# Ternary weights by two compares on VectorE, and the squared ReLU on ScalarE, in an eight-core attention and BitLinear kernel

## The chip, the cores and the metric

The kernel runs on the 8 cores of one Trainium2 chip. Each core takes one half of one of the four sequences (2048 of 4096 tokens, with 512 more as a halo for the attention window) and all of the weights; no core talks to another. The metric is the device time of the slowest core in microseconds (us).

Each core has five engines with queues of their own: TensorE (PE in the rows; PEld is its weight load), VectorE (DVE), ScalarE (ACT), GpSimd (POOL) and SyncE (SP). In this kernel POOL and SP do hardly more than issue DMAs. A queue is worked off in order, so an instruction that waits holds up all that stand behind it.

## The reference

One layer: sliding-window attention on a layer-normed input, added to it, and then a feed-forward block of two "BitLinear" layers with a squared ReLU between them. Only the second block bears on the change.

```python
def _bitlinear(x, w):
    w_scale = 1.0 / jnp.clip(jnp.mean(jnp.abs(w)), EPS)
    w_q = jnp.clip(jnp.round(w * w_scale), -1.0, 1.0) / w_scale
    x_scale = 127.0 / jnp.clip(jnp.max(jnp.abs(x), axis=-1, keepdims=True), EPS)
    x_q = jnp.clip(jnp.round(x * x_scale), -128.0, 127.0) / x_scale
    return jnp.einsum('bsd,hd->bsh', x_q, w_q)

h = _bitlinear(layernorm(x), w1)        # w1: 8192 x 2048
h = jnp.square(jax.nn.relu(h))
x = x + _bitlinear(h, w2)               # w2: 2048 x 8192
```

The weights become -1, 0 or 1 (times their mean magnitude), the activations integers up to 127 in magnitude, with one scale for each token.

## The kernel before

All engines' instructions are recorded by a helper (`P.emit`, `P.dma`) in the order of the program and replayed per engine. `waits` names semaphores and values; a wait on the current value of a semaphore that stores increment waits for all stores up to then. The helper puts a drain before an instruction that touches what an earlier one of its own engine wrote.

The work comes in phases with a barrier between them: 1b (layer norm, projections, sum of |w1|), 1c (attention, output projection, quantized activations), 2 (first BitLinear and squared ReLU) and 3 (second BitLinear). The change lies in phase 2 (`_ph_2`).

Phase 2 runs 8 groups `g` of 1024 hidden columns, and in each 16 token tiles `tc` of 128: 128 slots, slot = 16 g + tc. Before the first slot the 8 pieces of w1 for group 0 are quantized. In a slot the program emits, in this order:

- in even slots, while g < 7, `w1_piece` for the next group: POOL loads 1 MB of w1 in runs of 512 bytes once all earlier pieces are quantized; VectorE scales it (L953), ScalarE takes two Signs (L956, L960), VectorE adds them into bf16 (L963);
- in slots 0 to 63, `w2_mean_slice`: POOL loads 1 MB of w2 into one of two buffers `w2p`, ScalarE sums its magnitudes (Abs, L889). Slot 64 makes the mean of it (`w2_mean_finish`). In slots 65 to 127, `w2_quant_slice`: POOL loads 1 MB of w2 again, once the store of the slice before has landed; VectorE scales it (L924), ScalarE takes two Signs (L927, L931), VectorE adds them (L933), and SP stores the 0.5 MB to `w2q_hbm`. The 64th slice follows the last slot;
- 32 matmuls into one of two PSUM tiles `ps_f` (L996), once the tile two slots before has been evicted;
- the eviction: VectorE multiplies the PSUM tile by the token's factor into `hy` (L1003), once the matmuls and every earlier store of h are done; VectorE squares its positive part into one of two tiles `ht` (L1007) and takes the maximum per token (L1010); SP stores `ht`, 0.5 MB, to `h_hbm`. In the last group five small VectorE instructions make the scales of phase 3 (`s3col`, `fac3`).

With the Signs, w1 and w2 are held as -2, 0 or 2; the factors `fac2` and `fac3` have a 0.5 for that. Line numbers of DMAs in the profile are those of the helper (L182), so DMAs are told apart by their tensors; L208 and L212 are the helper's wait and drain.

Of the kernel before, what the change touches and what calls it, by code (L numbers as in the profile page):

```python
# [9 lines left out]
AF = mybir.ActivationFunctionType  # L10
ALU = mybir.AluOpType
AX = mybir.AxisListType
# [16 lines left out]
IC_M05, IC_P05, IC_EPS6, IC_EPS5, IC_M30, IC_30, IC_1480 = range(7)  # L29
# [212 lines left out]
def build_program(dev_taps=False, phases=("1a", "1b", "1c", "2p", "2", "3")):  # L242
# [30 lines left out]
    P = Prog(nc)  # L273
    import contextlib
    top = contextlib.ExitStack()
    with top:
# [6 lines left out]
        amax3c = top.enter_context(nc.sbuf_tensor("amax3c", [128, NT], F32))  # L283
        s3col = top.enter_context(nc.sbuf_tensor("s3col", [128, NT], F32))
        fac2 = top.enter_context(nc.sbuf_tensor("fac2", [128, NT], F32))
        fac3 = top.enter_context(nc.sbuf_tensor("fac3", [128, NT], F32))
# [3 lines left out]
        w2inv = top.enter_context(nc.sbuf_tensor("w2inv", [128, 1], F32))  # L290
# [7 lines left out]
        def phase_reset():  # L298
# [3 lines left out]
        cc_ = lambda i: consts[:, i:i + 1]  # L302
# [5 lines left out]
               waits=[("init_ld", init_done)])  # L308
# [542 lines left out]
        def _ph_2():  # L851
            NGRP = 8
            GH = HID // NGRP
            with contextlib.ExitStack() as ph:
# [6 lines left out]
                hy = A32.take(GH)  # L861
                ht = [A32.take(GH) for i in range(2)]
                w2p = [A32.take(DM) for i in range(2)]
                w2a = A16.take(DM)
                w2b = A16.take(DM)
                w2v = [A16.take(DM) for i in range(1)]
                tmp2 = A32.take(2)
                amaxg = A32.take(128)
                ps_f = [ph.enter_context(nc.psum_tensor(f"ps_f{i}", [128, GH], F32)) for i in range(2)]
# [6 lines left out]
                for tc in range(NT):  # L876
# [3 lines left out]
                        waits=([("w1m_done", P.val("w1m_done"))] if tc == 0 else []),  # L880
                        inc="f_fac")
# [33 lines left out]
                def w2_quant_slice(rc):  # L915
                    pb = rc % 2
                    w = [("w2q_st", P.val("w2q_st"))] if rc >= 2 else \
                        [("w2ab_done", P.val("w2ab_done"))]
                    ld = P.dma("gpsimd", w2p[pb][:], w2T[rc * 128:(rc + 1) * 128, :],
                               waits=w, inc="w2_ld2%d" % pb)  # L920
                    wtq = [("w2_ld2%d" % pb, ld), ("w2m_done", P.val("w2m_done"))]
                    if rc >= 2:
                        wtq.append(("w2_sg", 2 * rc - 2))
                    tqd = P.emit("vector", lambda e, pb=pb: e.tensor_scalar(  # L924
                        w2p[pb][:], w2p[pb][:], w2inv[:], None, ALU.mult),
                        waits=wtq, inc="w2_tq")
                    sad = P.emit("scalar", lambda e, pb=pb: e.activation(  # L927
                        w2a[:], w2p[pb][:], AF.Sign, bias=cc_(IC_M05)),
                        waits=[("w2_tq", tqd), ("w2_vq", P.val("w2_vq"))],
                        inc="w2_sg")  # L930
                    sbd = P.emit("scalar", lambda e, pb=pb: e.activation(  # L931
                        w2b[:], w2p[pb][:], AF.Sign, bias=cc_(IC_P05)), inc="w2_sg")
                    vq = P.emit("vector", lambda e: e.tensor_tensor(  # L933
                        w2v[0][:], w2a[:], w2b[:], ALU.add),
                        waits=[("w2_sg", sbd), ("w2q_st", P.val("w2q_st"))],
                        inc="w2_vq")
                    P.dma("sync", w2q_hbm[rc * 128:(rc + 1) * 128, :], w2v[0][:],
                          waits=[("w2_vq", vq)], inc="w2q_st")

# [32 lines left out]
                for g in range(NGRP):  # L972
                    gb = g % 2
                    f_w1q_need = P.val("f_w1q")

                    for tc in range(NT):
                        if tc % 2 == 0 and g + 1 < NGRP:
                            w1_piece(g + 1, tc // 2)
                        slot = g * NT + tc
                        if slot < 64:  # L980
                            w2_mean_slice(slot)
                        elif slot == 64:
                            w2_mean_finish()
                        elif slot - 65 < 64:
                            w2_quant_slice(slot - 65)
                        tb = tc % 2
                        wl = [("f_w1q", f_w1q_need), ("f_xq", f_xq_all)]
                        if P.val("f_ev") >= 2:
                            wl.append(("f_ev", P.val("f_ev") - 1))
                        first = True  # L990
                        for kc in range(16):
                            lhs = xqfm[:, kc * DM + tc * 128: kc * DM + (tc + 1) * 128]
                            for nb in range(2):
                                rhs = w1q[gb][:, kc * GH + nb * 512: kc * GH + (nb + 1) * 512]
                                fmm = P.emit("tensor", lambda e, l=lhs, r=rhs, nb=nb, kc=kc, tb=tb:
                                             e.matmul(ps_f[tb][:, nb * 512:(nb + 1) * 512],  # L996
                                                      l, r, start=(kc == 0), stop=(kc == 15)),
                                             waits=(wl if first else []),
                                             inc=("f_mm" if (kc == 15 and nb == 1) else None))
                                first = False  # L1000
                        wep = [("f_mm", fmm), ("f_fac", f_fac_all)]
                        whst = [("f_hst", P.val("f_hst"))] if P.val("f_hst") > 0 else []
                        yd = P.emit("vector", lambda e, tb=tb, tc=tc: e.tensor_scalar(  # L1003
                            hy[:], ps_f[tb][:], fac2[:, tc:tc + 1], None, ALU.mult),
                            waits=wep + whst, inc="f_ev")
                        hb = tc % 2
                        hd_ = P.emit("vector", lambda e, hb=hb: e.scalar_tensor_tensor(  # L1007
                            ht[hb][:], hy[:], 0.0, hy[:], ALU.max, ALU.mult),
                            inc="f_h")
                        P.emit("vector", lambda e, tc=tc, hb=hb, g=g: e.tensor_reduce(  # L1010
                            amaxg[:, g * NT + tc: g * NT + tc + 1].unsqueeze(2),
                            ht[hb][:, :].unsqueeze(1), AX.X, ALU.max))
                        P.dma("sync", h_hbm[tc * 128:(tc + 1) * 128, g * GH:(g + 1) * GH],
                              ht[hb][:], waits=[("f_h", hd_)], inc="f_hst")
                        if g == NGRP - 1:
                            P.emit("vector", lambda e, tc=tc: e.tensor_reduce(
                                amax3r[:, tc:tc + 1].unsqueeze(2),
                                amaxg.rearrange("p (g t) -> p t g", t=NT)[:, tc:tc + 1, :],
                                AX.X, ALU.max))
                            P.emit("vector", lambda e, tc=tc: e.tensor_scalar(  # L1020
                                amax3c[:, tc:tc + 1], amax3r[:, tc:tc + 1], 1e-5, None, ALU.max))
                            P.emit("vector", lambda e, tc=tc: e.reciprocal(
                                tmp2[:, 1:2], amax3c[:, tc:tc + 1]))
                            P.emit("vector", lambda e, tc=tc: e.tensor_scalar(
                                s3col[:, tc:tc + 1], tmp2[:, 1:2], 127.0, None, ALU.mult))
                            P.emit("vector", lambda e, tc=tc: e.scalar_tensor_tensor(
                                fac3[:, tc:tc + 1], amax3c[:, tc:tc + 1], 0.5 / 127.0,
                                w2m_col[:], ALU.mult, ALU.mult),
                                waits=[("w2m_done", P.val("w2m_done"))], inc="f_s3")
                    P.emit("tensor", lambda e: e.nop(),  # L1030
                           waits=[("f_mm", P.val("f_mm"))], inc="f_mm_g")
                w2_quant_slice(63)
            P.barrier("p2")

# [122 lines left out]
        if "2" in phases:  # L1157
            _ph_2()
# [78 lines left out]
```

How the kernel before makes its waits and increments, by code:

```python
    def then_inc(self, *a, **k):  # L35
        return self
# [168 lines left out]
            def body(eng):  # L205
                for fn, waits, inc, drain_before in self.ops[name]:
                    for s, v in waits:
                        eng.wait_ge(self.sems[s], v)
                    if fn is None:
                        continue
                    if drain_before:
                        eng.drain()
                    ins = fn(eng)
                    if inc is not None:
                        ins.then_inc(self.sems[inc[0]], inc[1])
```

## Time and profile before

| what | value |
|---|---|
| time, median of 2 runs | 6994.72 us (6987.59 to 7001.85) |
| the profiled execution's time | 6961.11 us |
| its span, slowest of 8 cores | 6959.5 us (others from 6912.2) |
| phase 2, first to last slot | about 2890 to 4766 us |

The profile is of one execution, on its slowest core. A page gives busy times by engine, and a trace can be asked for the chain of work that ended last (followed back from the last instruction, each step to what released it), for a timeline of a stretch, for groups of instructions by line and shape, and for what each DMA queue moved. In these views an entry such as `DMA h_hbm<-arena_f` is a store of h, from issue to landing; `q0` is POOL's DMA queue, and `q1` that of SP and ScalarE. An engine's "idle before" is the time in which it waited ahead of an instruction, with what ended the wait. PEclk is the granted TensorE clock as a share of its full speed.

### The profile page before, as it was taken

The numbers are of one execution on the slowest core, as the hardware profiler recorded it, in microseconds if no ns is written. First come the engines' busy times: TensorE is split into PE (matmuls) and PEld (weight loads), VectorE is DVE, ScalarE is ACT, GpSimd is POOL, SyncE is SP. The second block draws the span as 40 slices with busy tenths as digits, with TensorE's granted clock in tenths as the row PEclk, the third lists the DMA queues.
The fourth block names the chain that finished last, engine by engine and source line by source line (L and its number), as shares of the span: only waits on it lengthen the run. The fifth ranks groups of instructions, "written<-read, shape, count | busy, mean of one in ns | idle before, by whom it ended". The sixth has DMA issues, their size and how long they took to land.

```text
span 6959.5 us, 37166 instructions; the slowest of 8 cores (6912.2 to 6959.5 us)
## 1 busy us (share of the span) xinstructions
PE 3202.3 (46%) x12168; PEld 1278.8 (18%) x12168; DVE 2700.0 (39%) x2542; ACT 1311.0 (19%) x1432; POOL 369.0 (5%) x516
## 2 busy tenths in 40 slices
PE   0155252534434342266665555551454745565443
PEld 0022121111111110122222222220221212222111
DVE  2243343453434344233334444444443533433322
ACT  1333231303122120233333333321000000000000
POOL 1000000000000000000000000000000000000000
PEclk9677676877777676688887777775777977877776
DMA  8534424011110104555554444433577677777766
GB/s 195 155 110 116 108 93 103 0 60 31 46 39 30 55 15 80 122 169 169 169 169 142 154 155 156 148 130 131 159 174 162 148 146 163 148 155 166 155 188 198
DMA packets 447711, 872.30 MB, mean 125 GB/s; under 512 B 280608, under 2 KB 301088, under 8 KB 393760
## 3 DMA queue, kind: packets, MB, share of 16 engines
q0 software_dynamic: 81920, 457.21, 26.6%
q1 hardware_dynamic: 232480, 379.16, 17.4%
q10 hardware_dynamic: 133120, 33.56, 3.2%
q8 instruction: 98, 1.61, 0.1%
q14 instruction: 93, 0.76, 0.0%
HBM read 491.29 MB, written 334.50 MB: 119 GB/s over the span
## 4 chain that ended last, share of the span: by engine, by line
DMA 36%; DVE 21%; ACT 10%; PE 9%; ACTq 8%; issue 6%; SPq 5%; DVEq 5%; POOLq 0%; PEldq 0%; POOL 0%
DMA yacc_hbm<-arena_f 13%; DMA h_hbm<-arena_f 5%; ACTq L186 4%; SPq L186 4%; DMA arena_f<-w2T 4%; DVEq L212 4%; ACTq L212 3%; DVE arena_f L1118 3%; DMA arena_f<-x_tm 3%; PE ps_o L777 3%; DMA arena_f<-w1T 3%; DMA arena_f<-h_hbm 2%; DMA w2q_hbm<-arena_bf 2%; ACT arena_bf L927 2%; DMA arena_f<-x_hbm 2%
## 5 line engine op out<-in xcount | busy, mean ns | idle before, releaser
L1106 PE MATMUL ps<-arena_bf 128*128 128x512 bf16 x4096 | 1064.5, 426 | 1101.6 <-DMA arena_bf<-hq_hbm 641.8
L996 PE MATMUL ps_f<-arena_bf 128*128 128x512 bf16 x4096 | 1103.8, 437 | 902.1 <-DVE arena_f L1003 721.7
L1106 PEld LDWEIGHTS ps<-arena_bf 128*128 128x128 bf16 x4096 | 431.7, 107 | 1734.3 <-issue 1369.9
L996 PEld LDWEIGHTS ps_f<-arena_bf 128*128 128x128 bf16 x4096 | 439.3, 109 | 1566.2 <-issue 1227.3
L1118 DVE COPY arena_f<-ps 128x2048 f32<-128x2048 f32 x128 | 293.3, 2291 | 929.8 <-POOLq L1131 525.6
L777 PE MATMUL ps_o<-arena_bf 128*128 128x512 bf16 x1024 | 268.4, 422 | 360.5 <-DVE arena_f L787 339.1
L551 PE MATMUL ps_k<-arena_bf 128*128 128x512 bf16 x320 | 85.2, 427 | 643.9 <-DMA arena_bf<-xn_hbm 636.3
L719 DVE TENSOR_TENSOR arena_f<-arena_f,arena_bf 128x1024 f32<-128x1024 f32 x128 | 156.8, 1225 | 495.0 <-ACT arena_f L713 485.3
L1003 DVE TENSOR_SCALAR arena_f<-ps_f,fac 128x1024 f32<-128x1024 f32 x128 | 163.7, 1279 | 347.1 <-DMA h_hbm<-arena_f 338.0
L956 ACT ACTIVATE arena_bf<-arena_f,consts_sb 128x2048 bf16<-128x2048 f32 x64 | 128.1, 2002 | 843.9 <-DVE arena_f L953 843.9
L182 POOL DMA_DIRECT2D arena_f<-w1T x128 | 109.3, 859 | 3325.2 <-SPq L198 1599.6
L697 PE MATMUL ps_st<-arena_bf 128*128 128x512 bf16 x512 | 158.1, 440 | 263.2 <-DMA arena_bf<-v_hbm 252.4
L551 PE MATMUL ps_q<-arena_bf 128*128 128x512 bf16 x1024 | 238.5, 396 | 55.9 <-ACT arena_bf L566 55.9
L734 PE MATMUL ps_z<-arena_bf,ones_sb 128*128 128x512 bf16 x256 | 116.4, 455 | 319.4 <-ACT arena_bf L726 319.1
L927 ACT ACTIVATE arena_bf<-arena_f,consts_sb 128x2048 bf16<-128x2048 f32 x64 | 128.1, 2001 | 582.6 <-DVE arena_f L924 582.6
L726 ACT ACTIVATE arena_bf<-arena_f,consts_sb 128x1024 bf16<-128x1024 f32 x128 | 158.7, 1240 | 360.5 <-DVE arena_f L719 358.9
L427 DVE TENSOR_TENSOR arena_bf<-arena_bf,arena_f 128x512 bf16<-128x512 bf16 (+1 forms) x36 | 50.5, 1403 | 399.4 <-ACT arena_bf L560 398.0
L777 PEld LDWEIGHTS ps_o<-arena_bf 128*128 128x128 bf16 x1024 | 104.3, 106 | 525.4 <-issue 441.1
L1126 POOL DMA_DIRECT2D yacc_hbm<-arena_f x112 | 110.8, 989 | 1602.5 <-DVE arena_f L1118 1544.5
L317 ACT ACTIVATE arena_f<-arena_f 128x1024 f32<-128x1024 f32 x36 | 38.1, 1057 | 822.6 <-DVE arena_f L787 613.3
L741 PE MATMUL ps_pv<-arena_bf 128*128 128x512 bf16 x512 | 188.7, 456 | 0.0
L933 DVE TENSOR_TENSOR arena_bf<-arena_bf 128x2048 bf16<-128x2048 bf16 x64 | 78.4, 1225 | 272.9 <-ACT arena_bf L931 272.9
(112 smaller groups left out, 3449.1 us busy)
## 6 DMA issues: line engine op xcount, KB each, us to landing
arena_f<-w1T POOLq DMA_DIRECT2D x128, 1024.0 KB, 9.0
arena_f<-w2T POOLq DMA_DIRECT2D x128, 1024.0 KB, 9.8
yacc_hbm<-arena_f POOLq DMA_DIRECT2D x128, 1024.0 KB, 9.1
h_hbm<-arena_f SPq DMA_DIRECT2D x128, 512.0 KB, 3.3
arena_f<-h_hbm SPq DMA_DIRECT2D x128, 512.0 KB, 6.8
arena_f<-x_tm SPq DMA_DIRECT2D x36, 1024.0 KB, 5.8
w2q_hbm<-arena_bf SPq DMA_DIRECT2D x64, 512.0 KB, 2.6
arena_bf<-w2q_hbm POOLq DMA_DIRECT2D x64, 512.0 KB, 11.0
```

The source lines that it names most:

```text
L186: return self.emit(eng, lambda e, o=out, i=in_: e.dma_start_transpose(o, i), waits, inc, 16, nodrain=True)
L212: eng.drain()
L551: e.matmul(o, l, r, start=st_, stop=sp),
L697: e.matmul(ps_st[sb][:, half * GQ:(half + 1) * GQ], l, r, start=(dc == 0), stop=(dc == 1)),
L726: ex = P.emit("scalar", lambda e, ktp=ktp: e.activation(pt_sb[:, 2 * ktp * GQ:(2 * ktp + 2) * GQ], u_s[:], AF.Exp, scale=cc_(IC_30), bias= ...
L741: P.emit("tensor", lambda e, l=lhsv, pvh=pvh, kt=kt: e.matmul(ps_pv[pvh][:], l, pt_sb[:, kt * GQ:(kt + 1) * GQ], start=(kt == 0), stop=(kt ...
L777: e.matmul(ps_o[:], l, r, start=(kc == 0), stop=(kc == 15)),
L927: sad = P.emit("scalar", lambda e, pb=pb: e.activation(w2a[:], w2p[pb][:], AF.Sign, bias=cc_(IC_M05)), waits=[("w2_tq", tqd), ("w2_vq", P. ...
L996: e.matmul(ps_f[tb][:, nb * 512:(nb + 1) * 512], l, r, start=(kc == 0), stop=(kc == 15)),
L1003: yd = P.emit("vector", lambda e, tb=tb, tc=tc: e.tensor_scalar(hy[:], ps_f[tb][:], fac2[:, tc:tc + 1], None, ALU.mult), waits=wep + whst, ...
L1106: e.matmul(ps3[tb][:, nb * 512:(nb + 1) * 512], l, r, start=(kc == 0), stop=(kc == 7)),
L1118: evd = P.emit("vector", lambda e, tb=tb, eb=eb: e.tensor_copy(ev[eb][:], ps3[tb][:]), waits=wev, inc="g_ev")
```

## The change

In `w2_quant_slice` the scaling pass and the two Signs on ScalarE are gone. VectorE compares twice, each time scaling on the way, (w2 times the inverse mean) >= 0.5 and >= -0.5, each into a bf16 tile of ones and zeros, and a third VectorE instruction adds the two and subtracts one. w2 is now held as -1, 0 or 1, and `fac3` loses its factor 0.5. `w1_piece` keeps its Signs.

The eviction moves to ScalarE: a Relu with the token's factor as its scale reads PSUM and writes `hy`, without a wait on the stores of h, and a Square writes `ht`, with that wait. The maximum stays on VectorE and now waits for the Square. The order of emission within a slot stays as it was.

```diff
--- before.py
+++ after.py
@@ -918,22 +918,14 @@
                         [("w2ab_done", P.val("w2ab_done"))]
                     ld = P.dma("gpsimd", w2p[pb][:], w2T[rc * 128:(rc + 1) * 128, :],
                                waits=w, inc="w2_ld2%d" % pb)
-                    wtq = [("w2_ld2%d" % pb, ld), ("w2m_done", P.val("w2m_done"))]
-                    if rc >= 2:
-                        wtq.append(("w2_sg", 2 * rc - 2))
-                    tqd = P.emit("vector", lambda e, pb=pb: e.tensor_scalar(
-                        w2p[pb][:], w2p[pb][:], w2inv[:], None, ALU.mult),
-                        waits=wtq, inc="w2_tq")
-                    sad = P.emit("scalar", lambda e, pb=pb: e.activation(
-                        w2a[:], w2p[pb][:], AF.Sign, bias=cc_(IC_M05)),
-                        waits=[("w2_tq", tqd), ("w2_vq", P.val("w2_vq"))],
-                        inc="w2_sg")
-                    sbd = P.emit("scalar", lambda e, pb=pb: e.activation(
-                        w2b[:], w2p[pb][:], AF.Sign, bias=cc_(IC_P05)), inc="w2_sg")
-                    vq = P.emit("vector", lambda e: e.tensor_tensor(
-                        w2v[0][:], w2a[:], w2b[:], ALU.add),
-                        waits=[("w2_sg", sbd), ("w2q_st", P.val("w2q_st"))],
-                        inc="w2_vq")
+                    P.emit("vector", lambda e, pb=pb: e.tensor_scalar(
+                        w2a[:], w2p[pb][:], w2inv[:], 0.5, ALU.mult, ALU.is_ge),
+                        waits=[("w2_ld2%d" % pb, ld), ("w2m_done", P.val("w2m_done"))])
+                    P.emit("vector", lambda e, pb=pb: e.tensor_scalar(
+                        w2b[:], w2p[pb][:], w2inv[:], -0.5, ALU.mult, ALU.is_ge))
+                    vq = P.emit("vector", lambda e: e.scalar_tensor_tensor(
+                        w2v[0][:], w2a[:], -1.0, w2b[:], ALU.add, ALU.add),
+                        waits=[("w2q_st", P.val("w2q_st"))], inc="w2_vq")
                     P.dma("sync", w2q_hbm[rc * 128:(rc + 1) * 128, :], w2v[0][:],
                           waits=[("w2_vq", vq)], inc="w2q_st")
 
@@ -1000,16 +992,17 @@
                                 first = False
                         wep = [("f_mm", fmm), ("f_fac", f_fac_all)]
                         whst = [("f_hst", P.val("f_hst"))] if P.val("f_hst") > 0 else []
-                        yd = P.emit("vector", lambda e, tb=tb, tc=tc: e.tensor_scalar(
-                            hy[:], ps_f[tb][:], fac2[:, tc:tc + 1], None, ALU.mult),
-                            waits=wep + whst, inc="f_ev")
+                        P.emit("scalar", lambda e, tb=tb, tc=tc: e.activation(
+                            hy[:], ps_f[tb][:], AF.Relu, scale=fac2[:, tc:tc + 1]),
+                            waits=wep, inc="f_ev")
                         hb = tc % 2
-                        hd_ = P.emit("vector", lambda e, hb=hb: e.scalar_tensor_tensor(
-                            ht[hb][:], hy[:], 0.0, hy[:], ALU.max, ALU.mult),
-                            inc="f_h")
+                        hd_ = P.emit("scalar", lambda e, hb=hb: e.activation(
+                            ht[hb][:], hy[:], AF.Square),
+                            waits=whst, inc="f_h")
                         P.emit("vector", lambda e, tc=tc, hb=hb, g=g: e.tensor_reduce(
                             amaxg[:, g * NT + tc: g * NT + tc + 1].unsqueeze(2),
-                            ht[hb][:, :].unsqueeze(1), AX.X, ALU.max))
+                            ht[hb][:, :].unsqueeze(1), AX.X, ALU.max),
+                            waits=[("f_h", hd_)])
                         P.dma("sync", h_hbm[tc * 128:(tc + 1) * 128, g * GH:(g + 1) * GH],
                               ht[hb][:], waits=[("f_h", hd_)], inc="f_hst")
                         if g == NGRP - 1:
@@ -1024,7 +1017,7 @@
                             P.emit("vector", lambda e, tc=tc: e.tensor_scalar(
                                 s3col[:, tc:tc + 1], tmp2[:, 1:2], 127.0, None, ALU.mult))
                             P.emit("vector", lambda e, tc=tc: e.scalar_tensor_tensor(
-                                fac3[:, tc:tc + 1], amax3c[:, tc:tc + 1], 0.5 / 127.0,
+                                fac3[:, tc:tc + 1], amax3c[:, tc:tc + 1], 1.0 / 127.0,
                                 w2m_col[:], ALU.mult, ALU.mult),
                                 waits=[("w2m_done", P.val("w2m_done"))], inc="f_s3")
                     P.emit("tensor", lambda e: e.nop(),
```

## Rows read from the trace of the kernel before

**Rows 1.** The page's first line

```profile
span 6959.5 us, 37166 instructions; the slowest of 8 cores (6912.2 to 6959.5 us)
```

**Rows 2.** Windows: length, busy us (x instructions), PEclk, DMA share, GB/s

```profile
2890.00:3700.00 810.00, 522.97 (x2048) 212.53 (x2046) 314.52 (x257) 255.41 (x194) 73.16 (x98) 0.83 0.52 169
3700.00:4766.00 1066.00, 581.30 (x2052) 227.26 (x2052) 458.29 (x448) 336.44 (x175) 64.06 (x86) 0.76 0.42 146
```

**Rows 3.** Chain ending last: start us, us, what; 31 such stores

```profile
2907.96 12.42 DMA h_hbm<-arena_f
...
3657.37 11.98 DMA h_hbm<-arena_f
```

**Rows 4.** The same chain, first half of phase 2, one pair of slots

```profile
3208.37 11.46 DMA h_hbm<-arena_f
...
3219.92 1.28 DVE arena_f L1003
```

**Rows 5.** Timeline, that pair: start us, us, engine, operation [idle before <-releaser]

```profile
3206.36 1.18 POOL L182 DMA_DIRECT2D arena_f<-w1T  x1 [22.24 <-DVE arena_bf L963]
...
3209.18 0.53 POOL L182 DMA_DIRECT2D arena_f<-w2T  x1 [1.11 <-ACT arena_f L889]
...
3223.75 1.28 DVE L953 TENSOR_SCALAR arena_f<-arena_f,w1inv 128x2048 f32<-128x2048 f32 x1
...
3229.22 1.22 DVE L963 TENSOR_TENSOR arena_bf<-arena_bf 128x2048 bf16<-128x2048 bf16 x1 [4.19 <-ACT arena_bf L960]
...
3231.01 1.17 POOL L182 DMA_DIRECT2D arena_f<-w1T  x1 [21.30 <-DVE arena_bf L963]
```

**Rows 6.** DMA queues, 3212 to 3213 us: packets, MB, engine share

```profile
q0 software_dynamic: 70, 0.29, 101.1%
```

**Rows 7.** DMA queues, 3213 to 3214 us

```profile
q0 software_dynamic: 46, 0.25, 90.3%
q1 hardware_dynamic: 10, 0.04, 10.0%
```

**Rows 8.** Chain of work, second half of phase 2

```profile
3999.85 3.88 DMA w2q_hbm<-arena_bf
...
4004.27 6.80 DMA arena_f<-w2T
...
4011.16 1.30 DVE arena_f L924
...
4012.64 2.00 ACT arena_bf L927
...
4016.70 1.24 DVE arena_bf L933
...
4018.00 2.61 DMA w2q_hbm<-arena_bf
```

**Rows 9.** Stores to w2q_hbm: issue ns, first and last start us

```profile
L182 SPq DMA_DIRECT2D w2q_hbm<-arena_bf x64: 319/320/320, 3724.5 to 4778.5; - x64
```

**Rows 10.** Loads from w2T issued from 3906 to 4530 us

```profile
DMA to landing us min/median/max: 5.4/6.1/7.7
```

**Rows 11.** Timeline, second half, a slot after its w1 piece

```profile
4045.50 1.28 DVE L924 TENSOR_SCALAR arena_f<-arena_f,w2inv 128x2048 f32<-128x2048 f32 x1
```

**Rows 12.** VectorE by line, shape: busy us, mean ns | idle before

```profile
L1007 DVE SCALAR_TENSOR_TENSOR arena_f<-arena_f 128x1024 f32<-128x1024 f32 x128 | 156.8, 1225 | 12.2 <-issue 0.4
...
L933 DVE TENSOR_TENSOR arena_bf<-arena_bf 128x2048 bf16<-128x2048 bf16 x64 | 78.4, 1225 | 272.9 <-ACT arena_bf L931 272.9
...
L1140 DVE SCALAR_TENSOR_TENSOR arena_f<-arena_f,fac 128x2048 f32<-128x2048 f32 x16 | 37.6, 2352 | 270.7 <-DMA arena_f<-x_hbm 270.7
...
L363 DVE TENSOR_SCALAR arena_bf<-arena_f 128x2048 bf16<-128x2048 f32 x20 | 26.9, 1346 | 1.6
```

**Rows 13.** ScalarE by line and shape, the same columns

```profile
L713 ACT ACTIVATE arena_f<-ps_st,consts_sb 128x1024 f32<-128x1024 f32 x128 | 142.5, 1113 | 192.2 <-PE ps_st L697 184.4
...
L317 ACT ACTIVATE arena_f<-arena_f 128x1024 f32<-128x1024 f32 x36 | 38.1, 1057 | 822.6 <-DVE arena_f L787 613.3 <-DMA arena_f<-x_tm 209.3
```

## Prediction

> **What bounds the kernel now.** The change touches only phase 2, the first feed-forward matmul, in whose 128 slots VectorE, ScalarE and two DMA queues work around one 128x1024 tile of h. I read the page first for the span [rows 1], then cut the span into stages and kept the two halves of phase 2: slots 0 to 63, 2890 to 3700 us, and slots 64 to 127, 3700 to 4766 us [rows 2]. In neither is an engine full: the 32 matmuls of a slot take 523/64 = 8.2 us and 581/64 = 9.1 us, where the slots last 12.7 and 16.7 us. So each half is a loop of waits, and I read the chain of waits in each, then the timeline around it.
>
> First half. The chain passes through the store of h in every second slot: 31 such pieces, the first at 2907.96 and the last at 3657.37 us [rows 3], 749.4/30 = 24.98 us for a pair of slots. In the pair shown the store is issued at 3208.37 and lands 11.46 us later; only then may VectorE evict the next tile (L1003, 3219.92) [rows 4]. Why 11 us for 0.5 MB: POOL had just issued a w1 piece (3206.36), a w2 load, and another w2 load (3209.18) [rows 5], 3 MB in all. From 3212 to 3213 us the engines still carry nothing but POOL's queue q0 [rows 6]; the store's queue q1 first moves in the next microsecond [rows 7], some 5 us after its issue. The loop closes thus: landing, eviction, squaring, reduction, then the w1 piece (L953 at 3223.75, two Signs, L963 at 3229.22), then POOL's next burst at 3231.01 [rows 5]. From burst to landing 3219.83 - 3206.36 = 13.47 us, from landing to the next burst 11.18 us.
>
> Second half. The chain is the w2 quantization, one buffer deep: load of w2 (6.80 us), L924 (1.30), two Signs on ScalarE (2.00 the first), L933 (1.24), store of w2q (2.61), and only then the next load [rows 8]. The 64 stores start from 3724.5 to 4778.5 us [rows 9], 1054.0/63 = 16.73 us each. From L924's start to the store's issue, 4011.16 to 4018.00, are 6.84 us. A typical load lands in 6.1 us [rows 10]. Store 2.61, about 0.5 to POOL's issue, load 6.1, 6.84 and 0.1 make 16.15; the other 0.58 us are slots in which a load takes longer or VectorE comes late: at 4045.50 L924 starts with no idle time before it [rows 11], because eviction, squaring, reduction and the w1 piece stood ahead of it.
>
> **The change part by part.** *w2 quantization, 64 slices.* It removes one f32 VectorE pass, both Signs and the bf16 add, and puts in two compares from f32 to bf16 and one scalar_tensor_tensor, all on VectorE, so two crossings between engines go too. The compares: no compare is in the trace; the nearest row has the same shape and types and also two operations, L363, 1.35 us; L924 itself takes 1.30. I take 1.30. Bounds: 1.28, and 2.30 if a compare ran at the rate of one element a cycle that L1007 shows (1.225 us for 1024 elements, so about 1.07 more for 2048) [rows 8, 12]. The last pass: L933 adds two bf16 tiles of this size in 1.225 us, but is a tensor_tensor; the scalar_tensor_tensors of the trace, L1007 and L1140 (2.35 us for 2048), run at half that rate, though on f32 [rows 12]. Bounds 1.23 and 2.35; I take 2.30, by the kind of operation. Sum 1.30 + 1.30 + 2.30 + 0.15 for gaps = 5.05 us, against 6.84: 1.79 us less a slice.
>
> The Trainium skill bears on this pass: "Vector Engine (DVE) Microarchitecture Reference", section 5.1, lists copy, cast, tensor_scalar and tensor_tensor as what the doubled rate on 16-bit data is enabled for, and not scalar_tensor_tensor. By it the add gives up its rate in the fusion, the sum stays as above; without it the pass would cost 1.23 us, a rival below. No row of this trace shows a bf16 scalar_tensor_tensor.
>
> *Eviction and squaring, 128 slots.* L1003 (1.28 us) and L1007 (1.23 us) leave VectorE. In their place ScalarE does a Relu out of PSUM, by the nearest row L713, 1.11 us, and a Square, by L317, 1.06 us [rows 4, 12, 13]. Relu no longer waits for the store of h; Square does, and the reduction, left on VectorE, now waits for Square.
>
> First half: behind the waiting Square stand, on ScalarE, the next slot's Signs and its Abs, and behind the Abs the w2 loads on POOL. After the landing now come eviction 1.28, squaring 1.23 and two gaps, 2.7 us, before the reduction; then come Square 1.06 and 0.1 to VectorE. The rest of the 11.18 us stays, so 1.5 us go from each pair. Relu lies ahead of the landing and costs nothing there; without that cover it would cost 1.1. The even slot's store is issued some 0.6 us later after the burst's start and the second w2 load some 2.4 us later (its Abs now stands behind Relu and Square), but q1 moves only when w1 is done, about 7 us after the burst's start, when all of these are queued again. So I keep 13.47 us to the landing. 32 x 1.5 = 48 us.
>
> Second half: 63 periods. 1.79 us by the shorter chain. VectorE's queue is 2.5 us lighter in every slot, so that in slots with a w1 piece it no longer comes late; of the 0.58 us above I give 0.45 back. Against it, the store of h now follows the w2q store after 0.3 us on SP's queue and not after 2.5, since Square has long been done. In company a w2q store took 3.88 us (3999.85), alone 2.61 [rows 8]; the bounds of this are 0 and 1.27, and as the w2q store goes first in one queue I take 0.2. Sum 1.79 + 0.45 - 0.20 = 2.04, x 63 = 129 us. The matmuls have room: 9.1 us of 14.7. fac3's constant costs nothing: same instruction.
>
> Total 48 + 129 = 177 us. The profiled execution took 6961 us (span 6959.5), so 6784 for its like; the median of the runs shown is 6995, 34 above, and I predict on that: 6995 - 177 = 6818 us.
>
> **The rivals.**
>
> Doubled rate for the last pass: 1.07 x 63 = 67 us more, 6751. L933 speaks for it, L1007 and L1140 against.
>
> Compares at one element a cycle: each 1.0 us dearer, 2.0 x 63 = 126, 6944. L363 speaks against.
>
> The landing moves with the second w2 load: 2.4 us later in each pair, 77 us, the first half ends 29 us slower, 6895. For it: the store lands close to the burst's end, when all 3.5 MB are through. Against: rows 7 show it starting as soon as w1 is through, not at the end.
>
> Turns from the start: if the store, issued behind w1, were served in alternation with it, its 0.5 MB would be through with about 1 MB of reads, some 9.5 us after the burst's start, 4 us earlier: 32 x 4 = 128 more, 6690. Rows 6 speak against. The Trainium skill's "DMA: Bandwidth & Descriptors", section "Queues, rings and completion order", has each DMA engine take turns between its queues, packet by packet; by that rule alone this would be the time, and this trace, 5 us without a byte on q1, disagrees.
>
> Slower: the w2q store with the h store right behind it lands late. It is in the loop 63 times. It decides when the store takes more than 2.81 + 177/63 = 5.6 us; at the 11.46 us that a store took in the burst [rows 4] it costs 8.65 x 63 = 545 us more, 7363. For it: a store in company did take that long. Against: there 3 MB were ahead in another queue, here only 0.5 MB follow in the same.
>
> **How the numbers follow.** Forecast 0.57, doubled rate 0.12, slow compares 0.10, late landing 0.12, turns 0.05, slower 0.04. About 2% of 6995 us, 140 us, is what a measurement of this kernel can tell from no change. The forecast's own range is 6770 to 6870: a w2q store with no effect of company 13 us lower, one with 0.5 us more of it 32 higher, a landing that differs by 1 us 32 either way. So most of it, 0.50, is faster by over 2%, 0.07 is within. With the doubled rate and the turns: faster 0.67; with slow compares and late landing: same 0.29; slower 0.04. The range that leaves out no more than 2 in 10 reaches below the doubled rate and past the late landing: 6735 to 6905.
>
> **What would show it.** In the trace after: pairs of slots of 23.4 us in the first half, h stores still landing near 11 us in every second slot, Square waiting on them. In the second half w2q stores 14.7 us apart; compares near 1.3 us, the last pass 2.3 us, w2q landing in 2.6 to 3 us; L1003's successor never waiting on a store. Phase 3 and all before 2890 us unchanged. Wrong would be: matmuls becoming the wait of the first half (2 x 8.2 us of 23.4 leaves room, at a lower granted clock less), or VectorE waiting on Square in the second.

## The result and the profile after

The changed kernel takes 6789.57 us, the median of 11 runs (6766.74 to 6855.04), and the kernel before 7001.1 us, the median of 10 runs (6987.48 to 7041.31). The ratio is 0.970 [0.9671, 0.9729]: faster by 3.0%, some 210 us, where the forecast was 177 us and 6818.

In the profiled execution of the changed kernel one die ran at a lower granted clock than the other. So I read core 4 here, an undisturbed core and the one whose rows stand before the prediction, and give medians over the eight cores for whole stages. The page's first line and the list of cores:

```profile
span 6845.7 us, 37081 instructions; the slowest of 8 cores (6729.1 to 6845.7 us)
```

```profile
core 4: 6755.1 us, clock 0.753
...
die 0 (median of its cores): 6809.9 us, clock 0.721
die 1 (median of its cores): 6744.4 us, clock 0.751
```

Core 4 went from 6959.5 [rows 1] to 6755.1 us, 204 us less. The windows of its two halves of phase 2, columns as in [rows 2]:

```profile
2895.00:3671.00 776.00, 506.16 (x2043) 211.94 (x2042) 160.68 (x134) 388.88 (x319) 70.36 (x94) 0.83 0.54 174
3671.00:4562.00 891.00, 500.96 (x1974) 206.93 (x1972) 438.88 (x378) 224.19 (x171) 58.70 (x84) 0.78 0.50 174
```

In the first half VectorE's busy time fell from 314.52 to 160.68 us and ScalarE's rose from 255.41 to 388.88: the eviction moved. In the second half ScalarE fell too, from 336.44 to 224.19, since it lost two Signs of 2 us a slice and gained a Relu and a Square of 1.1 us each. No engine is full in either half, as before. Measured between events instead of window edges, on the median of the eight cores, the first half (first store of h to first store of w2q) went from 820 to 780 us, 40 less, and a slice of the second (63 periods between w2q stores) from 16.69 to 14.13 us, 2.56 x 63 = 161 less. Nearly the whole gain lies in these two loops; from the last w2q store to the end core 4 takes 2181 us before and 2194 after.

The chain of waits of core 4 in the first half, two pairs of slots (start us, us, what), answers [rows 4]:

```profile
3201.08 1.06 ACT arena_f L999
...
3202.20 11.51 DMA h_hbm<-arena_f
...
3213.84 1.06 ACT arena_f L999
...
3216.14 1.29 DVE arena_f L945
...
3225.96 11.72 DMA h_hbm<-arena_f
```

The wait on the store of h is still there and as long as it was. It is now Square (L999) that waits, and only Square, the reduction and the w1 piece (L945) follow it; eviction has gone from between. The chain in the second half answers [rows 8]:

```profile
3990.66 6.30 DMA arena_f<-w2T
...
3997.10 0.09 DVE arena_bf L921
...
3997.23 2.36 DVEq L212
...
3999.66 2.30 DVE arena_bf L926
...
4002.02 2.64 DMA w2q_hbm<-arena_bf
...
4005.21 5.25 DMA arena_f<-w2T
...
4015.53 4.03 DMA w2q_hbm<-arena_bf
```

The loop is the same too: load, three passes, store, next load. From the first compare (L921, 3997.10; the most of both compares stands on the chain as the wait of the drain L212 in front of the last pass) to the store's issue at 4002.02 there are now 4.92 us, and no other engine in them. The prices, by line and shape on core 4, costliest first:

```profile
L926 DVE SCALAR_TENSOR_TENSOR arena_bf<-arena_bf 128x2048 bf16<-128x2048 bf16 x64 | 146.7, 2292 | 5.5 <-issue 0.9
L995 ACT ACTIVATE arena_f<-ps_f,fac 128x1024 f32<-128x1024 f32 x128 | 142.5, 1113 | 26.1 <-PE ps_f L988 15.9
...
L999 ACT ACTIVATE arena_f<-arena_f 128x1024 f32<-128x1024 f32 x128 | 135.2, 1057 | 665.3 <-DMA h_hbm<-arena_f 660.7
...
L921 DVE TENSOR_SCALAR arena_bf<-arena_f,w2inv 128x2048 bf16<-128x2048 f32 x64 | 82.3, 1286 | 344.8 <-DMA arena_f<-w2T 344.7
L924 DVE TENSOR_SCALAR arena_bf<-arena_f,w2inv 128x2048 bf16<-128x2048 f32 x64 | 81.9, 1280 | 0.0
```

Last, the landing of w2 loads issued from 3906 to 4330 us, where [rows 10] had a median of 6.1 us:

```profile
DMA to landing us min/median/max: 5.0/5.4/7.6
```

### The profile page after: what moved, and what is told of

It reads as the page before. It is cut to its first block, busy times and chain, and to the rows that moved or that the text cites. A ratio compares the mean times of both kernels' runs of the same rounds, so it can differ in the third digit from the quotient of the medians.

```text
span 6845.7 us, 37081 instructions; the slowest of 8 cores (6729.1 to 6845.7 us)
## 1 busy us (share of the span) xinstructions
PE 3338.6 (49%) x12168; PEld 1315.6 (19%) x12168; DVE 2527.8 (37%) x2350; ACT 1339.6 (20%) x1560; POOL 365.8 (5%) x516
## 4 chain that ended last, share of the span: by engine, by line
DMA 38%; DVE 19%; PE 10%; ACTq 9%; ACT 7%; issue 6%; SPq 5%; DVEq 5%; POOLq 0%; PEldq 0%
DMA yacc_hbm<-arena_f 13%; DMA h_hbm<-arena_f 5%; DMA arena_f<-w2T 5%; DVEq L212 5%; ACTq L212 5%; SPq L186 5%; ACTq L186 4%; PE ps_o L777 4%; DMA arena_f<-x_tm 3%; DVE arena_f L1111 3%; DMA w2q_hbm<-arena_bf 3%; DMA arena_f<-w1T 3%; DVE arena_bf L926 2%; DMA arena_f<-h_hbm 2%; DMA arena_f<-x_hbm 2%
## 5 line engine op out<-in xcount | busy, mean ns | idle before, releaser
L1099 PE MATMUL ps<-arena_bf 128*128 128x512 bf16 x4096 | 1090.4, 434 | 1114.3 <-DMA arena_bf<-hq_hbm 649.2
L777 PE MATMUL ps_o<-arena_bf 128*128 128x512 bf16 x1024 | 303.1, 463 | 354.9 <-DVE arena_f L787 333.6
L1002 DVE TENSOR_REDUCE arena_f<-arena_f 128x1 f32<-128x1024 f32 x128 | 155.6, 1216 | 486.4 <-ACT arena_f L999 486.4
L551 PE MATMUL ps_q<-arena_bf 128*128 128x512 bf16 x1024 | 277.7, 444 | 23.9 <-ACT arena_bf L566 23.9
L999 ACT ACTIVATE arena_f<-arena_f 128x1024 f32<-128x1024 f32 x128 | 135.3, 1057 | 652.1 <-DMA h_hbm<-arena_f 647.5
L948 ACT ACTIVATE arena_bf<-arena_f,consts_sb 128x2048 bf16<-128x2048 f32 x64 | 128.1, 2002 | 486.1 <-DVE arena_f L945 486.1
L921 DVE TENSOR_SCALAR arena_bf<-arena_f,w2inv 128x2048 bf16<-128x2048 f32 x64 | 82.4, 1287 | 349.4 <-DMA arena_f<-w2T 349.3
L317 ACT ACTIVATE arena_f<-arena_f 128x1024 f32<-128x1024 f32 x36 | 38.0, 1057 | 860.5 <-DVE arena_f L787 643.0
```

The costliest lines, as they stand in the source:

```text
L551: e.matmul(o, l, r, start=st_, stop=sp),
L777: e.matmul(ps_o[:], l, r, start=(kc == 0), stop=(kc == 15)),
L1099: e.matmul(ps3[tb][:, nb * 512:(nb + 1) * 512], l, r, start=(kc == 0), stop=(kc == 7)),
```

## The experiments

Each edit is against the changed kernel and is shortened here to what changes. "First half" and "slice" are the medians over eight cores explained above. Ratios are to the kernel before, timed on the same chip.

| kernel | median us | before us | ratio [95%] | first half us | slice us |
|---|---|---|---|---|---|
| before | | 7001.1 | | 820 | 16.69 |
| changed | 6789.57 | 7001.1 | 0.970 [0.9671, 0.9729] | 780 | 14.13 |
| e1 | 6872.42 | 6996.69 | 0.9824 [0.9792, 0.9855] | 823 | 14.90 |
| e2 | 6913.89 | 6996.69 | 0.989 [0.9857, 0.9923] | 781 | 16.22 |
| e3 | 6733.1 | 6996.69 | 0.9631 [0.9601, 0.9662] | 781 | 13.31 |
| e4 | 6600.23 | 6996.69 | 0.9433 [0.9395, 0.9471] | 779 | 11.00 |
| e5 | 6619.18 | 7012.31 | 0.9444 [0.9404, 0.9485] | 606 | 14.15 |
| e6 | 6585.45 | 7012.31 | 0.94 [0.9365, 0.9436] | 652 | 13.57 |
| e7 | 6359.53 | 7012.31 | 0.9069 [0.9037, 0.91] | 607 | 9.98 |
| e8 | 6801.2 | 6948.48 | 0.9781 [0.9747, 0.9816] | 784 | 14.73 |
| e9 | 6571.9 | 6948.48 | 0.9444 [0.9409, 0.9479] | 667 | 13.50 |
| e10 | 6063.63 | 6948.48 | 0.8725 [0.8696, 0.8754] | 514 | 8.23 |
| e11 | 6011.72 | 6948.48 | 0.865 [0.8618, 0.8681] | 460 | 8.21 |

**e1, the quantization alone.** The eviction is put back on VectorE:

```diff
-P.emit("scalar", ... hy[:], ps_f[tb][:], AF.Relu, scale=fac2[:, tc:tc + 1]), waits=wep, ...)
+P.emit("vector", ... hy[:], ps_f[tb][:], fac2[:, tc:tc + 1], None, ALU.mult), waits=wep + whst, ...)
-P.emit("scalar", ... ht[hb][:], hy[:], AF.Square), waits=whst, ...)
+P.emit("vector", ... ht[hb][:], hy[:], 0.0, hy[:], ALU.max, ALU.mult), ...)
```

> The w2 quantization by two compares alone; eviction and squaring stay on VectorE as before. Theory: in the second half of phase 2 the chain from load to store falls from 6.84 to 5.0 us, but the store of h is still issued 2.5 us after the w2q store and runs into the w2 load, so the load still lands in about 6.1 us, and VectorE still comes late after a w1 piece; about 14.8 us a slice, 1.95 x 63 = 122 us less than before: 6880 us. First half unchanged at 25.0 us a pair. Rival: the earlier landing of the load (5.3 us in the changed kernel) comes with the shorter loop itself; then the load lands in 5.3 here too, 14.1 us a slice, 6837 us.

The time is the theory's within 8 us. The first half stays at 823 us, so the 40 us there belong to the eviction. A slice takes 14.90 us, 1.79 less than before's 16.69, the size of the shorter chain. The typical w2 load lands as late as before:

```profile
DMA to landing us min/median/max: 5.5/6.1/7.9
```

**e2, the eviction alone.** The old quantization (VectorE scaling, two Signs, bf16 add) is put back, and the 0.5 of `fac3`:

```diff
-tensor_scalar(w2a, w2p, w2inv, 0.5, mult, is_ge); tensor_scalar(w2b, w2p, w2inv, -0.5, mult, is_ge)
-scalar_tensor_tensor(w2v, w2a, -1.0, w2b, add, add)
+tensor_scalar(w2p, w2p, w2inv, None, mult); Sign(w2a, w2p, -0.5); Sign(w2b, w2p, +0.5)
+tensor_tensor(w2v, w2a, w2b, add)
```

> Eviction and squaring on ScalarE alone; w2 quantized with the Signs as before. Theory: first half as in the changed kernel, 23.7 us a pair, 38 us less; second half: the chain stays 6.84 us, but the store of h follows the w2q store at once and is out of the load's way, so the load lands in about 5.3 us and VectorE is never late: 15.5 us a slice, 75 us less; 6888 us in all. Rival: the whole gain of the second half is the shorter chain; then the load lands in 6.1 us, 16.3 us a slice, 6938 us.

The time lies midway between theory and rival. The first half is that of the changed kernel, 781 us. In the second a slice gains 0.47 us only, which is the rival's number, though the loads did what the theory said (median 5.3 us). The chain of core 4 shows where it went:

```profile
4011.24 3.81 DMA w2q_hbm<-arena_bf
...
4015.60 5.15 DMA arena_f<-w2T
...
4027.69 2.65 DMA w2q_hbm<-arena_bf
```

The load takes 5.15, but one of the two stores takes 3.81 and not 2.65: part of what the load gains comes back there. On the mean of core 4's 64 slices the load falls from 6.27 us in the kernel before to 5.36, and the w2q store rises from 2.74 to 3.30, in slices with a w1 load just before and in those without (3.5 and 3.2); why it is so long in e2 no run shows. The two halves add up: gains of 1.76% (e1) and 1.10% (e2) make 2.86, and the whole change gives 3.0, the same within the intervals. Neither half alone is clear of 2%. The Trainium skill, "ScalarE: Activation LUTs", section "Rules for kernel authors", sends relu to VectorE, for a rate that it has in bf16. Here the source is f32 in PSUM, and the traces have ScalarE a little ahead by price, Relu 1113 ns against 1.28 us for VectorE's L1003 [rows 4], and clearly by place: ScalarE has done Relu before Square's wait begins.

**e8, where the faster loads come from.** From slot 65 on, the store of h waits until the w2q store has landed:

```diff
-ht[hb][:], waits=[("f_h", hd_)], inc="f_hst")
+ht[hb][:], waits=[("f_h", hd_)] +
+([("w2q_st", P.val("w2q_st"))] if slot >= 65 else []), inc="f_hst")
```

> The changed kernel with one wait more: from slot 65 on, SP issues the store of h only when the w2q store of that slot has landed, some 2.7 us after its issue, about where it stood before the change. Theory: the load of w2 lands in 5.3 us and not in 6.1 because the store of h is through before the load starts; delayed, the store runs into the load again: 6.1 us, 14.9 us a slice, 50 us more than the changed kernel, 6840. Rival: the load is faster for another reason, and with the h store away from it the w2q store may gain: 14.1 us a slice or less, 6790 or below.

A slice takes 14.73 us against 14.13, as the theory said within 0.2, the ratio is 0.8 points above the changed kernel's, and the loads are late again:

```profile
DMA to landing us min/median/max: 5.5/6.0/8.1
```

So the median load falls from 6.0 or 6.1 to 5.4 us because the store of h is through before the load starts. The queues show it: on core 4 of the changed kernel, from 4004 to 4005 us and then from 4006 to 4007 us, around the load issued at 4005.21:

```profile
q1 hardware_dynamic: 113, 0.40, 96.6%
```

```profile
q0 software_dynamic: 14, 0.11, 40.7%
```

In e1, from 4034 to 4035 us, the load issued at 4033.10 shares the engines with the store of h:

```profile
q1 hardware_dynamic: 67, 0.21, 55.7%
q0 software_dynamic: 9, 0.07, 47.6%
```

**e3, the last pass at the rate of an add.** The same weights, but for values at exactly 0.5 or -0.5, from two strict compares and a difference:

```diff
-w2a: 0.5, mult, is_ge;  w2b: -0.5, mult, is_ge;  scalar_tensor_tensor(w2v, w2a, -1.0, w2b, add, add)
+w2a: 0.5, mult, is_gt;  w2b: -0.5, mult, is_lt;  tensor_tensor(w2v, w2a, w2b, subtract)
```

> The changed kernel with the last pass as a tensor_tensor: the compares are > 0.5 and < -0.5, their difference is the ternary weight. Theory: the pass runs at the doubled rate, 1.23 us in place of 2.29, and stands in the loop 63 times: 67 us less than the changed kernel, 6723. Rival: the shorter loop runs into the end of the w1 load more often, so that the w2q store takes back half: 6755.

```profile
L926 DVE TENSOR_TENSOR arena_bf<-arena_bf 128x2048 bf16<-128x2048 bf16 x64 | 78.4, 1225 | 5.5 <-issue 0.9
```

The pass falls from 2292 to 1225 ns, by 1.07 us, and the slice by 0.82: 52 us of the theory's 67. The rest went into the loads, whose median rises from 5.4 to 5.7 us. The prediction's rival of the doubled rate thus priced the rate rightly; it is the kind of instruction that lacks it.

**e4, w2 loads one slice ahead.** A load into one of the two buffers waits for the quantization two slices before, not for the last store:

```diff
-w = [("w2q_st", P.val("w2q_st"))] if rc >= 2 else \
+w = [("w2_vq", P.val("w2_vq") - 1)] if rc >= 2 else \
```

> The changed kernel with one wait moved: the w2 load of a slice waits for the slice two before to be quantized (its buffer is free then), and no longer for the w2q store one before. Theory: the loop of load, quantization and store is what sets the 14.1 us a slice; opened, the slice falls to the next limit, VectorE with 12.9 us in slots with a w1 piece and 6.1 without, some 10.5 us: 227 us less than the changed kernel, 6563. Rival: the DMA engines limit instead, loads and stores slowing each other to about 12.5 us a slice: 6690. If the loop is not what sets the time: 6790.

The slice falls to 11.00 us, 3.13 less. That is short of the theory: with load and store off the chain, the next wait comes forward. The chain of core 4 in the second half:

```profile
3996.96 9.93 DMA h_hbm<-arena_f
...
4007.01 1.06 ACT arena_f L999
...
4009.31 1.29 DVE arena_f L945
...
4019.20 2.30 DVE arena_bf L926
...
4021.97 9.63 DMA h_hbm<-arena_f
```

It is now the loop of the first half: store of h, Square, w1 piece, w2 slice, store of h. The w2 loads have a median landing of 8.8 us and no one waits for them.

**e5, Square waits for its own buffer's store.** The two tiles `ht` get a semaphore each:

```diff
-whst = [("f_hst", P.val("f_hst"))] if P.val("f_hst") > 0 else []
+hs = "f_hst%d" % (tc % 2)
+whst = [(hs, P.val(hs)), ("f_rd", P.val("f_rd") - 1)] if P.val(hs) > 0 else []
 # the reduction gets inc="f_rd", the store of h inc=hs
```

> The changed kernel with the Square waiting only for the store of its own buffer two slots before (and for the reduction that read it), not for the store of the slot before. Theory: the landing of that store, 11 to 12 us in every second slot, sets the 23.7 us of a pair in the first half; without it the next limit is the w1 piece's own loop (load 9.5, scaling 1.5, Signs 4.0, add 1.2, issue 0.6) at 17 us or the matmuls at 16.4: some 17.5 us a pair, 198 us less than the changed kernel, 6592. Rival: the 3.5 MB of a pair saturate the DMA engines and the stores only wait elsewhere: 20 us a pair, 6670. If the wait is hidden anyway: 6790. The second half stays at 14.1 us a slice.

The first half falls from 780 to 606 us, 18.93 a pair, between the theory's 17.5 and the rival's 20. Stores of h issued from 2950 to 3400 us land later than ever, and it costs nothing:

```profile
DMA to landing us min/median/max: 10.8/12.7/14.9
```

The chain of core 4 is now the w1 piece, load and four passes:

```profile
3189.80 11.45 DMA arena_f<-w1T
...
3201.35 1.30 DVE arena_f L945
...
3202.79 2.00 ACT arena_bf L948
3204.79 1.90 ACT arena_bf L952
...
3206.78 1.24 DVE arena_bf L955
...
3208.57 9.97 DMA arena_f<-w1T
```

So the landing, 11.65 of a pair's 23.92 us in the changed kernel, was in the loop only because Square waited for the store just issued and not for the one two slots before.

**e6 and e9, longer runs in the w1 load.** Loads of 1 MB of w1 in runs of 8 KB (e6, with other weights) and, with the right weights in another order in the buffer, of 4 KB (e9). The lines are e9's; e6 reads 128 rows of 2048 weights in their place:

```diff
-w1p[pb].rearrange("p (kc j) -> p kc j", j=128),
-w1T[:, g * GH + pi * 128: g * GH + (pi + 1) * 128].rearrange("(kc p) j -> p kc j", p=128),
+w1p[pb].rearrange("p (k j) -> p k j", j=GH),
+w1T[pi * 256:(pi + 1) * 256, g * GH:(g + 1) * GH].rearrange("(k p) j -> p k j", p=128),
```

> The changed kernel with every w1 piece read as 128 rows of 8 KB in place of 2048 runs of 512 bytes: the same bytes, but other weights than the slot needs, so that the output is not the reference's. Theory: the store of h starts only when w1 is through, and w1 takes about 5 us because of its short runs; with long ones it takes 2.5, the store lands some 2.4 us earlier in each pair, 77 us, and the 8 pieces ahead of the first slot save some 15: 6700. Rival: the store waits for POOL's queue as such, whatever its runs; then it lands near 11 us after its issue as before and only the 15 us go: 6775.

> The changed kernel with each w1 piece cut the other way, 256 rows of w1 by the 1024 columns of the group, so that its runs are 4 KB long and the weights are the right ones. Theory: it is the number of short runs that cost the first half 4 us a pair, as the pieces read in 8 KB runs showed; 4 KB runs give nearly the same: 20.5 us a pair, 13.6 us a slice, 25 us ahead of the first slot, 6600. Rival: the time of the burst goes with the length of the run between 512 bytes and 8 KB, so that half is won: 6690.

Landings of w1 loads issued from 2950 to 3400 us on core 4, first in the changed kernel, then in e9:

```profile
DMA to landing us min/median/max: 9.5/10.1/10.8
```

```profile
DMA to landing us min/median/max: 5.3/5.7/7.3
```

The pair of slots falls to 20.4 us (e6) and 20.8 (e9), and the store of h behind a w1 load lands in 7.45 us on the mean of core 4 in e6, not in 11.65. The gain comes in both halves (slices of 13.57 and 13.50 us, with w2q stores of 2.65 on the mean in e6 where the changed kernel has 3.06). That is more than e6's theory gave; e9's, made after e6, holds within 0.3 us in both loops.

But the store does not start when w1 is through, as the prediction and e6's theory read it. On the mean of 31 pairs of core 4 the store's first bytes come 7.4 us after the start of the burst in the changed kernel, where w1 lands after 9.9, and 6.4 us after it in e6, where w1 lands after 5.5. Of the 4.2 us by which the store lands sooner from its own issue, 1.1 lie ahead of its first bytes (4.9 to 3.8 us) and 3.1 behind them (6.8 to 3.7 us), where it shares the engines with the loads. One such store of e6 is issued at 3202.29; its first bytes, from 3206 to 3207 us:

```profile
q0 software_dynamic: 30, 0.25, 85.5%
q1 hardware_dynamic: 9, 0.04, 8.9%
```

**e7, e10, e11, the waits opened together.** e7 joins e3, e4 and e5. e10 adds e9's load and lets w1 load one piece ahead; e11 gives w1 the two compares and the difference of e3:

```diff
 # e10
-w = [("f_w1q", P.val("f_w1q"))] if idx >= 2 else []
+w = [("f_w1q", P.val("f_w1q") - 1)] if idx >= 2 else []
 # e11: no Signs; fac2 with 1.0 / 127.0
+tensor_scalar(sa_s, w1p, w1inv, 0.5, mult, is_gt); tensor_scalar(sb_s, w1p, w1inv, -0.5, mult, is_lt)
+tensor_tensor(w1q, sa_s, sb_s, subtract)
```

> e3, e4 and e5 together. Theory: both loops opened, phase 2 at about 17.5 us a pair in the first half and 9.5 to 10 us a slot in the second: 198 + 260 less than the changed kernel, some 6330. Rival: with both open the DMA engines or TensorE set the pace, 20 us a pair in both halves: 118 + 260 less at most, 6410 to 6450.

> e7 with the w1 pieces in 4 KB runs and their load one piece ahead (it waits for the piece two before). Theory: what sets the 19.0 us a pair of e7's first half is the loop of a w1 piece, load 11 us, scaling, Signs and add; with it opened the matmuls are next, 16.4 us a pair, and the second half goes to 9.3 us a slot, VectorE waiting for the Signs: 66 + 43 + 30 less than e7, 6220. Rival: the DMA engines already set the pace in e7: 6330.

> e10 with the w1 pieces quantized by two compares and a subtraction on VectorE, as w2 is in e3. Theory: VectorE no longer waits for two Signs in slots with a w1 piece (16.2 us a pair in place of 18.9), and the second half follows the matmuls at 8.5 us a slot: 50 less than e10, 6170. Rival: TensorE and the DMA engines set the pace in e10 already: no difference from e10 beyond 10 us.

e7 is 30 us from its theory and 50 from its rival. e10 beats both its numbers, the nearer one by 156 us (on a chip on which the kernel before is 0.9% faster than on e7's): 16.06 us a pair, 8.23 a slice, and the first store of h comes 62 us sooner than in e7, as group 0's eight pieces load by the same lines. e10 joins two edits, and no run parts them. e11 differs from e10 (the intervals do not touch), so the Signs were still in the loop of the first half, which falls from 514 to 460 us; it is the fastest of all, 13.5% under the kernel before. Its windows on its slowest core (core 1), one in each half, columns as in [rows 2]:

```profile
2860.00:3290.00 430.00, 428.56 (x1985) 193.83 (x1984) 186.86 (x152) 258.25 (x247) 79.29 (x92) 1.00 0.87 298
3400.00:3800.00 400.00, 351.57 (x1571) 155.29 (x1569) 313.32 (x315) 107.64 (x99) 50.70 (x67) 0.94 0.92 308
```

In the first half TensorE is busy for 428.56 of 430 us at a granted clock of 1.00: there the matmuls are the bound at last. In the second the DMA share is 0.92.

## Why the prediction was right, and where it was not

The forecast of 6818 us was 28 above the median, the range (6735 to 6905) held it, and the direction rests on the two loops that it named. By its own steps:

- *Prices.* Relu 1113 ns, Square 1057, the compares 1286 and 1280, the last pass 2292: each within 20 ns of the value taken. From the first compare to the store's issue 4.92 us, where 5.05 was said. Choosing the last pass by the kind of operation and not by its type was right: e3 shows 1225 ns for a tensor_tensor of the same tiles.
- *First half, 1.5 us a pair.* The path from the landing to the next burst did shrink by that: on core 4 its mean over 32 pairs went from 11.28 to 9.80 us (most pairs 11.18 and 9.68). The step that failed is "So I keep 13.47 us to the landing": from the burst's start to the landing the mean went from 13.64 up to 14.12 us. The store is issued 2.47 us after the burst's start, not 1.94, and takes as long from its own issue as before, 11.65 us against 11.69. So its landing is later by as much as it is issued later. That q1 moves only when w1 is done does not hold in the kernel before either. The w1 piece of [rows 5], issued at 3206.36, lands at some 3215.9, and q1 moves from 3213 on [rows 7]:

```profile
DMA to landing us min/median/max: 9.5/9.5/9.5
```

A pair fell from 24.92 to 23.92 us, by 1.0 and not 1.5. The stage gained 40 us (36 on core 4), not 48. The pair shown above has the burst that answers [rows 5], issued at 3199.66 and again at 3223.86:

```profile
3199.66 1.17 POOL L182 DMA_DIRECT2D arena_f<-w1T  x1 [18.20 <-DVE arena_bf L955]
...
3204.77 0.53 POOL L182 DMA_DIRECT2D arena_f<-w2T  x1 [3.41 <-ACT arena_f L889]
...
3223.86 1.17 POOL L182 DMA_DIRECT2D arena_f<-w1T  x1 [18.56 <-ACT arena_f L889]
```

The second w2 load is now 5.1 us behind the first instruction of the burst, where it was 2.8 [rows 5]; these 2.3 us did not reach the landing, which moved by 0.5 us, so this rival falls.
- *Second half, 2.04 us a slice.* The chain's 1.79 is what e1 gains in all, without the eviction. The mis-sized term is the w2 load. It was kept at 6.1 us, with 0.45 for long loads and a late VectorE; its median fell to 5.4 and its mean over the 64 slices of core 4 from 6.27 to 5.50, since the store of h, no longer waiting for its eviction, goes out right behind the w2q store and is through before the load begins. The prediction saw that store come forward and priced only the harm to its neighbour. e8, which holds it back, undoes 0.60 of the 0.77 us by which the changed kernel's slice is shorter than e1's. The harm itself, +0.20 for company, measures +0.32 on the means of core 4 (2.74 to 3.06), but not by the h store behind it: with that store held back in e8 it is much the same, 3.02. On this core the long ones are those in the slice behind a w1 load, 3.86 us on the mean of 22, where the other 41 take 2.64. The one of 4.03 us is issued at 4015.53, a w1 load at 4005.73, and with w1 landing in 5.7 us (e6) the mean is 2.65. How w1 does this is not shown: that load has landed, 9.5 us after its issue, by the time the store is issued. In sum 2.56 x 63 = 161 us instead of 129.
- *The total.* The first half gave 8 us less than forecast and the second 32 more. That the total is nearer than the second half alone is luck: the two errors have opposite signs.
- *The rivals.* Doubled rate and slow compares fall by the prices. The landing with turns from the start, 9.5 us after the burst, does not show: the mean is 14.12. The slow case, a w2q store of over 5.6 us, does not come up: the mean is 3.06 and the longest on core 4 takes 5.2. Of the two things that would have been wrong, neither happened: Relu waited 15.9 us on matmuls in all, and the reduction 0.8 us on Square in the second half.

What was not asked in the prediction is why a pair with 2 x 8.2 us of matmuls lasts 24 us. e5, e9 and e10 answer it in three parts: a wait for a store that the instruction doesn't need, a load in short runs, and a load issued only when the piece before is done.

## What to carry to other kernels

When work is moved off a waiting engine, ask which transfers now go out earlier and what they make room for, not only what they crowd: here that made a load that is in the loop 63 times 0.7 us shorter. A wait on a shared count of stores waits for the newest of them; give each buffer its own count, and issue loads on the buffer that comes free and not on the last result. One such wait opened (e4 or e5) gave 2.7 or 2.6% beyond the 3.0 of the whole change, and the chain of waits named each in its turn.

## What the runs showed of the hardware

A store of h on SP's queue, issued while POOL's queue holds 2 to 3 MB of loads, shows its first bytes only some 4 to 5 us later: on the mean of 31 on core 4, 5.1 us in the kernel before, 4.9 in the changed one and 3.8 in e6. One of each: issued at 3208.37 before [rows 4, 6, 7] and at 3202.29 in e6 (above); in the changed kernel it is issued at 3202.20, and from 3207 to 3208 us the first of it appears:

```profile
q1 hardware_dynamic: 2, 0.01, 2.0%
```

Alone a store of the same size is through in 2.6 us [rows 8]. The delay does not end with w1 (e6). Once the store has begun, the two queues go side by side, packet for packet; in the kernel before, from 3216 to 3217 us:

```profile
q0 software_dynamic: 41, 0.26, 62.4%
q1 hardware_dynamic: 39, 0.15, 36.9%
```

The Trainium skill, "DMA: Bandwidth & Descriptors", section "Queues, rings and completion order", has each DMA engine take turns between its queues, packet by packet. The trace agrees once the store is under way; the 4 to 5 us ahead of its first bytes the rule does not explain. What sets them stays open.

1 MB in runs of 512 bytes landed in 10.1 us and in runs of 4 KB or 8 KB in 5.7 (medians on core 4), in the same place of the loop. The Trainium skill, "DMA: Bandwidth & Descriptors", section "Specifications", gives 512 bytes as the smallest transfer for line rate; these loads are at that size and were not at the rate of the longer runs.

TensorE's granted clock was 0.83 and 0.78 in the halves of the changed kernel, where it waits in every pair or slice (a mix of its two levels), and 1.00, the upper level throughout, in e11's first half, where it was busy for 428.56 of 430 us: with the waits opened the clock rose too.
